# SyncE's load queue in the middle phase: the next group's x and z weights issued before the out weights and the decays' rows

### What is the reference?

```python
proj = hidden_states @ W_in.T                  # z, x, B, C, dt
x, B, C = split(silu(causal_conv4(xBC)));  dt = softplus(dt + dt_bias)
A_cum = cumsum(dt * A)                         # per chunk and head
Y_diag = einsum(C, B, exp(segsum(dt * A)), x * dt)          # in a chunk
state  = state * exp(A_cum_last) + einsum(B, decay, x * dt) # chunk to chunk
Y_off  = einsum(C, state, exp(A_cum))
y = Y_diag + Y_off + D_param * x
g = y * silu(z)
return (g * rsqrt(mean(g * g) + EPS)) * norm_w @ W_out.T
```

### Which lines change?

The round of SyncE's loop begins with the x and z weights of group gi. Before, the round of gi ended with the out weights of gi, the decays' rows `cum` of slot (gi, 1) and the rows `rise` of slot (gi, 0), which all stood ahead of the next round's x and z. After, these three belong to the next round and stand behind x and z. Buffers, waits and the amount of data are the same. After the last round the three loads of group 15 follow, behind the x and z loads for the next batch.

```diff
-                load_cum(k, 0, 1, 0)
-                with sp.Fori(1, G) as gi:
+
+                def round_of(gi, second=False):
                     load_in(gi + (sx + 1), gi * GC + X0, gi * 4 + (sz + 2), gi * GC + Z0)
+                    if not second:
+                        load_out(gi + (k * G - 1), gi - 1)
+                    load_cum(k, gi, -1, 0)
+                    if not second:
+                        load_rise(k, gi, -2, 1)
                     load_cum(k, gi, -1, 1)
                     load_rise(k, gi, -1, 0)
                     load_cum(k, gi, 0, 0)
                     load_rise(k, gi, -1, 1)
                     load_cum(k, gi, 0, 1)
                     load_rise(k, gi, 0, 0)
-                    load_out(gi + k * G, gi)
-                    load_cum(k, gi, 1, 0)
-                    load_rise(k, gi, 0, 1)
+
+                round_of(1, second=True)
+                with sp.Fori(2, G) as gi:
+                    round_of(gi)
                 if k + 1 < batches:
                     load_in(sx + G + 1, B0, sz + 4 * G + 2, DT0, HEADS)
+                load_out(k * G + G - 1, G - 1)
+                load_cum(k, G - 1, 1, 0)
+                load_rise(k, G - 1, 0, 1)
                 load_cum(k, G - 1, 1, 1)
```

### What does the profiler show before the change?

One profiled execution on the slowest core, in us unless ns is written; L12 is line 12 of the kernel. 1 busy time (PEld: TensorE's weight loads), 2 busy tenths in 40 slices (PEclk: granted clock), 3 DMA queues, 4 the chain that ended last, 5 costly groups with the idle time before them and its releaser, 6 DMA issues. The chain is left out here.

```text
span 2528.8 us, 44170 instructions
## 1 busy us (share of the span) xinstructions
PE 2287.8 (90%) x11910; PEld 1784.3 (71%) x11910; DVE 1726.4 (68%) x3568; ACT 1431.3 (57%) x2891; POOL 1475.5 (58%) x1306
## 2 busy tenths in 40 slices
PE   5799976999999999999878999999999998579997
PEld 3677754777777777777656777777777776358775
DVE  6422276678887888778867878787878787653225
ACT  5133324677667766777536677667766775413331
POOL 2876331666666666666416666666666665178533
PEclk8999988999999999999889999999999999689999
DMA  8665441333343334333204433443334332166545
GB/s 333 230 183 162 134 130 33 101 89 87 95 97 94 87 87 95 104 87 87 70 12 97 105 87 87 95 104 87 87 95 103 88 87 50 51 229 188 159 150 167
DMA packets 204905, 285.33 MB, mean 113 GB/s; under 512 B 16288, under 2 KB 148458, under 8 KB 204816
## 3 DMA queue, kind: packets, MB, share of 16 engines
q1 hardware_dynamic: 185936, 219.18, 32.8%
q0 software_dynamic: 18880, 65.02, 8.3%
HBM read 225.43 MB, written 58.72 MB: 112 GB/s over the span
## 5 line engine op out<-in xcount | busy, mean ns | idle before, releaser
L1297 POOL TENSOR_TENSOR mamba_mix<-mamba_mix,mamba_scores 128x512 f32<-128x512 f32 x256 | 330.6, 1291 | 279.4 <-ACT mamba_mix L1481 279.4
L1959 PE MATMUL mamba_p_proj<-mamba_xt_lo,mamba_in_hi 128*128 128x512 f32 x1056 | 463.7, 439 | 22.4 <-DVE mamba_bc L1670 15.4
L1960 PE MATMUL mamba_p_proj<-mamba_xt_hi,mamba_in_hi 128*128 128x512 f32 x1056 | 416.9, 395 | 0.0
L1961 PE MATMUL mamba_p_proj<-mamba_xt_hi,mamba_in_lo 128*128 128x512 f32 x1056 | 416.7, 395 | 0.0
L1477 ACT ACTIVATE mamba_mix<-mamba_cum_l,mamba_cum_g 128x128 f32<-128x128 f32 x1024 | 324.4, 389 | 0.3 <-DMA mamba_cum_l<-mamba_cum_rows 0.3
L1665 DVE SCALAR_TENSOR_TENSOR mamba_xs<-mamba_p_proj,mamba_taps,mamba_xs 128x511 f32<-128x511 f32 (+2 forms) x384 | 285.6, 744 | 43.3 <-ACT mamba_xs L1411 34.3
L1291 POOL TENSOR_TENSOR mamba_xend<-mamba_xdt,mamba_to_end_g 128x512 f32<-128x512 f32 x128 | 160.4, 1253 | 218.5 <-DVE mamba_xdt L1723 218.5
L1696 DVE TENSOR_TENSOR mamba_total<-mamba_p_out,mamba_total 128x512 f32<-128x512 f32 x256 | 177.0, 692 | 150.0 <-PE mamba_p_out L1995 145.6
L1959 PEld LDWEIGHTS mamba_p_proj<-mamba_xt_lo,mamba_in_hi 128*128 128x128 f32 x1056 | 201.6, 191 | 76.9 <-DVE mamba_bc L1670 15.9
L654 DVE TENSOR_TENSOR ffn_h<-ffn_p_gu,ffn_sil 128x256 f32<-128x256 f32 x110 | 46.9, 427 | 302.7 <-ACT ffn_sil L539 302.6
L1961 PEld LDWEIGHTS mamba_p_proj<-mamba_xt_hi,mamba_in_lo 128*128 128x128 f32 x1056 | 200.5, 190 | 45.4
(11 more groups left out here) (335 smaller groups left out, 5467.9 us busy)
## 6 DMA issues: line engine op xcount, KB each, us to landing
mamba_cum_l<-mamba_cum_rows SPq DMA_DIRECT2D x128, 512.0 KB, 6.1
mamba_rise<-mamba_exp_rows SPq DMA_DIRECT2D x256, 128.0 KB, 5.6
ffn_xs<-slots_in SPq DMA_DIRECT2D x78, 256.0 KB, 2.7
slots_out<-ffn_y SPq DMA_DIRECT2D x78, 256.0 KB, 2.4
mamba_raw_x<-in_t SPq DMA_DIRECT2D x34, 512.0 KB, 7.4
mamba_raw_z<-in_t SPq DMA_DIRECT2D x32, 512.0 KB, 8.1
mamba_raw_out<-out_t SPq DMA_DIRECT2D x32, 512.0 KB, 3.7
slots_out<-ffn_xs SPq DMA_DIRECT2D x1, 9984.0 KB, 42.5
```

The source lines that it names most:

```text
L1297: pool.tensor_tensor(mix[:, c % 2, :, :], mix[:, c % 2, :, :], scores[:, b * CPB + c, :].unsqueeze(1).broadcast_to([P, GH, P]), ALU.mult). ...
L1959: pe.matmul(bank, in_hi[:, piece, kk, :], xt_lo[:, kk, c], start=(kk == 0), stop=False)
L1960: pe.matmul(bank, in_hi[:, piece, kk, :], xt_hi[:, kk, c], start=False, stop=False)
L1961: last = pe.matmul(bank, in_lo[:, piece, kk, :], xt_hi[:, kk, c], start=False, stop=(kk == KT - 1))
```

### How long did it take before?

| what | value |
|---|---|
| median of 3 runs | 2528.11 us |
| span of the profiled execution | 2528.8 us |
| TensorE matmul, busy share of the span | 90% |
| VectorE, ScalarE, GpSimd, busy shares | 68%, 57%, 58% |
| 440 to 1240 us (first batch): TensorE matmul busy | 765.88 of 800 us, granted clock 0.99 |
| 1340 to 2150 us (second batch): TensorE matmul busy | 777.11 of 810 us, granted clock 0.99 |
| DMA share in these two stretches | 0.38 and 0.38 |
| from issue to landing, median: x, z, out weights | 7.4, 8.1, 3.7 us |

### Faster or slower?

Change in run time: +0.35%.

Over nine runs each, timed side by side on one chip, the kernel after took a median of 2534.18 us (2531.74 to 2537.29) and the kernel before 2525.83 us (2521.69 to 2528.56), so the change costs 8 us. The ratio is 1.0035, with a 95% interval of 1.0025 to 1.0045.

What follows compares the result with a forecast made beforehand. TensorE was taken to bound the groups' loops, its matmuls busy 96% of the time. 26 groups times 0.73 us gave 19 us off: 2528.1 - 19 = 2509 us, range 2501 to 2520.

Steps and rivals of the forecast that it cites:

- TensorE bounds the loops: In the groups' loops TensorE's matmuls are busy 96% of the time, so only what keeps TensorE waiting can pay.
- its wait for mix hangs on the x load: TensorE's chunk 3 needs GpSimd's product, queued behind ScalarE's rounding of late x weights: 8.7 us over twelve groups.
- the readers of the weights and rows behind the x and z loads would not suffer: Out weights and decays' rows queue behind 1 MB, but are read more than 10 us after they land today.
- Late rows: Rows cum and rise land late by 0.4 us more than is won in each of 30 groups: 2540 us, held unlikely.
- 26 groups times 0.73 is 19 us off, and little else: Removing TensorE's 0.73 us wait in 26 groups saves 19 us; the 24 short state waits (9.1 us) stay untouched.
- partial gain: TensorE soon meets its next wait, for the state or the z taps; called likelier than late rows, without its own size.

### Why was the prediction wrong?

The main cause of the measured outcome, 1.0035 of before: the early x weights bring GpSimd's instructions onto VectorE's boundary taps, and TensorE waits for the convolution instead of for mix. A boundary tap is an instruction of one to three columns that adds the end of the first token block to the convolution of the second; both its tensor inputs are in SBUF. Of 97 that start while a GpSimd instruction still has more than 0.25 us to run, 93 stand until it ends, up to 1.21 us where one takes 0.21 us alone. With these taps alone made to read one input from PSUM the changed kernel took 2496.15 us, 0.9896 of before.

- **That TensorE bounds the loops, and that its wait for mix hangs on the x load: right.** After the change ScalarE waited for x no more, and the mix wait of 8.7 us in 12 groups was gone. Over both batches it was 17.5 us in 24 groups.
- **That the readers of the weights and rows behind the x and z loads would not suffer: right.** The out weights landed in 6.0 us in place of 3.7, the rows of cum and rise in 6.4 and 5.9 in place of 6.1 and 5.6, and the only wait for one of them in the whole trace is 0.2 us, once. With the z weights put back to their old place the time stayed at 1.0034 of before. Late rows, which were named as the strongest way to a slower kernel, played no part. That the kernel is slower, which was held to be unlikely, came true by another mechanism.
- **"26 groups times 0.73 is 19 us off, and little else": this step failed, by its "little else".** The size of the removed wait was about right: with the taps reading PSUM in both kernels the new order saves 22 us (2518.14 less 2496.15). What was set at nothing, without a reason, is what the other engines run beside once they start earlier. The end of ScalarE's wait also releases GpSimd's x split (the low part of the x weights), its product for chunk 3 and, behind that in its queue, two square sums. On average over 24 groups the x split starts 1.05 us earlier and the first square sum 0.92 us, but the second x tile's convolution only 0.24 us, as a tap of the first tile is now held by the x split (1.06 us for 0.21 us of work). Its own second and third taps are then held by the square sums, 0.94 and 1.21 us where it was 0.47 and 0.70. So the convolution ends 0.72 us later than before, and TensorE's projection of z, which needs it, waits 0.92 us a group.
- **The net.** TensorE's matmuls waited 0.73 us a group for mix before and wait 0.92 us for the convolution after; its weight loads 1.14 us (13.7 us in 12 groups) and 1.58 us (18.9 in 12). The groups became 0.37 us longer, which lies between the two differences of 0.19 and 0.43. Over 30 groups that is 11.0 us in the two profiled loops, beside the 8 us of the timed runs.
- **The partial gain with "TensorE meeting its next wait (state, or the z taps)" came near the right wait, but not its price.** It was treated as a leftover of a gain. Before, the convolution was over only 0.35 us on average before TensorE started z, so there was slack for hardly any delay. A tap of 0.65 us for three columns was already in the trace of before, and so was the outcome itself: in two groups ScalarE did not wait for x, TensorE waited 0.94 and 0.95 us for the convolution, and they took 51.8 us where the groups with the wait took 50.9.

That it is the overlap and not the loads was shown from the other side too. With the loads in their new order and ScalarE's rounding of the x weights merely cut into seven pieces, and so made longer, the kernel took 0.9968 of before: the x split started 0.33 us later, and in 16 of 28 groups it no longer held VectorE up. The mean of the boundary taps fell from 611 to 415 ns, and the z wait from 11.0 to 2.0 us in 12 groups of the first batch. With only the second tile's taps reading PSUM the kernel took 0.9906 of before, with only the first tile's 1.0038: it is the square sums on the second tile's taps that must go for the loss to go.

The Trainium skill states such a rule, on its page SBUF — State Buffer, section "SBUF: two separate sides", under "Who interferes with whom": VectorE and GpSimd share a pair of SBUF ports by an exclusive lock held for the whole instruction, and a VectorE instruction with two SBUF inputs contends with a GpSimd instruction that reads SBUF, while one with at most one SBUF input, outside the two-port performance modes, does not. The trace agrees: the 94 boundary taps above 300 ns, all with two SBUF inputs, end 17 to 25 ns after a GpSimd instruction, and with one input in PSUM the taps take 207 ns on average. Had the prediction used it, the 1.26 to 1.28 us of each GpSimd instruction in the group shown would have been the term to set against the 0.73 us.

### What carries over to other kernels?

When a wait is taken away, list every engine that stood behind it and ask what each will now run beside, not only when the bounding engine gets its input. Where VectorE and GpSimd both work from SBUF, a VectorE instruction with both inputs there can cost its own time plus the rest of whatever GpSimd is doing; a tiny instruction whose maximum is more than five times its median (here 1208 and 213 ns) marks the place. One operand in PSUM protected it here, but only while the one behind it in line was not blocked in its stead. The two kernels that gained most by this leave out the first block's last columns and add others in PSUM in their place; one that has the right columns there was not built.

Earlier is not always better. With the taps as they are the groups were shortest when the x split started neither 0.43 us after chunk 2, ahead of the first tile's third tap, nor 1.5 us after it, but at 0.76 to 0.85 us, and did not hold VectorE up. So look in the trace of before for groups in which chance has already done what the change will do. Here there were two, and they were the slow ones.

One way out that no run tried stands in the code: TensorE's projection of z waits for a count that includes the last boundary tap, though this tap reads only `halo` and `xs` and not the PSUM bank that z overwrites. In the group shown the last large tap, which does read that bank, ended at 912.73 us, and TensorE was free for z at 913.00.

### What did the runs show of the hardware?

- An instruction of 128 x 3 elements with both tensor inputs in SBUF took up to 1.21 us beside GpSimd; with an input in PSUM the boundary taps took 207 ns on average. A GpSimd memset held up none of the four boundary taps that started beside it (206 to 211 ns).
- It works both ways. In the kernel with the rounding in pieces the x split took 1.27 to 1.28 us and VectorE's addition 1.52 us where the addition's start was 33 to 38 ns behind the split's; at 22 to 32 ns the addition took 0.42 us and the split 1.58 to 1.60 us. Square sums from 440 to 1240 us took 1326 ns on average in the kernel after, and 1393 ns with the taps reading PSUM.
- The blocking is passed on. Freed from it, the third tap took 0.21 us and the addition behind it 1.17 us in place of 0.41.
- More work on ScalarE (seven instructions for one, once a group) made the kernel faster, 0.9968 of before with 0.9958 to 0.9977, against 1.0035 without it.
